# Three up tiles kept in SBUF instead of one, gate integers and eight products on GpSimd, and partition maxima by transposes

### Which function is being tuned?

```python
def act_qdq(x):                       # 16 bits, ONE scale for the whole tensor
    scale = jnp.maximum(jnp.max(jnp.abs(x)) / 32767.0, 1e-12)
    return jnp.clip(jnp.round(x / scale), -32768.0, 32767.0) * scale

def ffn(x, w_gate, w_up, w_down):     # the weights: 4 bits in blocks of 32
    x = act_qdq(x)
    up = act_qdq(x @ lpbq_dequant(w_up).T)
    gate = act_qdq(x @ lpbq_dequant(w_gate).T)
    sig = jnp.clip(jnp.round(jax.nn.sigmoid(gate) * 65536.0), 0.0, 65535.0) / 65536.0
    gate = act_qdq(gate * sig)
    o = act_qdq(gate * up)
    return o @ lpbq_dequant(w_down).T
...
h = h + attn(layernorm(h))
h = h + ffn(layernorm(h), w_gate, w_up, w_down)
```

### What does the change do?

- Three up tiles are kept in SBUF: 6, 7 and 8. ScalarE copies their eighteen banks (before: six). Tile 7 goes partly into the place of the inputs, so its last four banks wait for its whole product. The second up pass makes six tiles. The products are taken in the order 8, 7, 0, 6, 1, 2, 3, 4, 5.
- GpSimd makes all gate integers (before: ScalarE one unit of a tile, VectorE the other).
- Eight of the products (the three-bank units with p = 1) are made by GpSimd, with both factors and the product as int32. All products are stored as int32 (before: float32). For tiles 0, 1 and 3 the gate factor's integers of the first unit are made by VectorE instead of ScalarE.
- The maxima over partitions at all barriers go by a transpose, a reduction, a diagonal and a product with ones on TensorE (before: only at the first; at the others by GpSimd's reduction over partitions). At the second barrier two, not three, of the low weight parts are made before the step size, and the third after it. At the third the transpose stands in TensorE's order between the third and the fourth bank of tile 0.

```diff
-KEPT = 2
+KEPT = (6, 7, 8)
+AGAIN = (0, 1, 2, 3, 4, 5)
+ORDER = (8, 7, 0, 6, 1, 2, 3, 4, 5)
+AHEAD_ON_DVE = (0, 1, 3)
...
-        gq = [WORK[:, k * U:(k + 1) * U].bitcast(I16) for k in (0, 1, 12, 8)]
-        sq = [WORK[:, (2 + k) * U:(3 + k) * U].bitcast(U16) for k in range(2)]
-        sg = [WORK[:, (4 + 2 * k) * U:(6 + 2 * k) * U] for k in range(2)]
-        up_kept = WORK[:, 8 * U:8 * U + M * FT].rearrange("p (m t) -> p m t", m=M)
-        g2q, uq = gq, [s.bitcast(I16) for s in sq]
+        gq = [WORK[:, k * U:(k + 1) * U].bitcast(I16) for k in range(4)]
+        sq = [WORK[:, (4 + k) * U:(5 + k) * U].bitcast(U16) for k in range(2)]
+        sg = [WORK[:, 6 * U:8 * U], WT[:, 0:2 * HID]]
+        kept6 = WORK[:, 8 * U:8 * U + M * FT].rearrange("p (m t) -> p m t", m=M)
+        kept7a = WORK[:, 8 * U + M * FT:8 * U + (M + 2) * FT].rearrange("p (m t) -> p m t", m=2)
+        kept7b = XQ[:, KEPT[0] * 4 * C:(KEPT[0] + 2) * 4 * C].rearrange("p (m t) -> p m t", m=M - 2)
+        kept8 = [s.rearrange("p (m t) -> p m t", m=3) for s in sg]
+        g2q = [WORK[:, 0:U].bitcast(I16), WORK[:, 2 * U:4 * U].bitcast(I32)]
+        uq = [WORK[:, U:2 * U].bitcast(I16), WORK[:, 4 * U:6 * U].bitcast(I32)]
...
+        GATES = [(*unit, 0) for unit in first_units()] + [(*unit, j) for j in range(1, NF) for unit in units(j, 2)]
+        def product_units():
+            parts = [[(0, 0, 3), (1, 3, 6)] for _ in ORDER]
+            parts[0] = [(0, 0, 1), (1, 1, 2), (0, 2, 3), (1, 3, 6)]
+            parts[-1] = [(0, 0, 3), (1, 3, 4), (0, 4, 5), (1, 5, 6)]
+            flat = [(p, a, b, j) for j, part in zip(ORDER, parts) for p, a, b in part]
+            return [(n, *unit) for n, unit in enumerate(flat)]
...
+        PRODUCTS = product_units()
+        def on_pool(n):
+            _, p, a, b, j = PRODUCTS[n]
+            return p == 1 and b - a == 3
+        def ahead_on_dve(n):
+            _, p, a, b, j = PRODUCTS[n]
+            return p == 0 and b - a == 3 and j in AHEAD_ON_DVE
+        def nth(n, kind):
+            return sum(kind(k) for k in range(n + 1))
+        def multiplied(n):
+            return (S["o_pool"], nth(n, on_pool)) if on_pool(n) else (S["o_dve"], n + 1 - nth(n, on_pool))
+        def quantised(n):
+            return (S["g2q_dve"], nth(n, ahead_on_dve)) if ahead_on_dve(n) else (S["g2q_act"], n + 1 - nth(n, ahead_on_dve))
+        def unit_of(j, m):
+            return next(n for n, p, a, b, t in PRODUCTS if t == j and a <= m < b)
+        def kept(j, a, b):
+            if j == KEPT[0]:
+                return [kept6[:, a:b, :]]
+            if j == KEPT[2]:
+                return [kept8[a // 3][:, a % 3:a % 3 + b - a, :]]
+            return [t for t in (kept7a[:, a:min(b, 2), :] if a < 2 else None, kept7b[:, max(a, 2) - 2:b - 2, :] if b > 2 else None)
+                    if t is not None]
...
...
+            def gate_integers(n, p, a, b, j):
+                if n >= 4:
+                    pool.wait_ge(S["g2_ready"], n - 3)
+                nc.gpsimd.tensor_scalar(gq[n % 4][:, 0:(b - a) * FT], gate(j, a, b), col("gate_factor"), None, ALU.mult
+                                        ).then_inc(S["gq_ready"], 1)
+            def gate_times_up(n, p, a, b, j):
+                pool.wait_ge(*quantised(n))
+                pool.wait_ge(S["uq_ready"], n + 1)
+                nc.gpsimd.tensor_tensor(gate(j, a, b).bitcast(I32), g2q[p][:, 0:(b - a) * FT], uq[p][:, 0:(b - a) * FT],
+                                        ALU.mult).then_inc(S["o_pool"], 1)
+            for k in range(4):
+                pool.wait_ge(S[f"h2_out{k}"], 16 * len(range(k, NALL, 4)))
+            pool.wait_ge(S["scal"], 1)
+            for unit in GATES:
+                gate_integers(*unit)
+            for unit in PRODUCTS:
+                if on_pool(unit[0]):
+                    gate_times_up(*unit)
...
+            def spread_maxima(n, a, b):
+                k = b - a
+                pe.wait_ge(S["loc"], n + 1)
+                nc.tensor.transpose(PSUM[0:k, MAX_BANKS[n], 0:P], amax[:, a:b], ident[:]).then_inc(S["xrow"], 1)
+                pe.wait_ge(S["xdiag"], n + 1)
+                nc.tensor.matmul(PSUM[:, MAX_BANKS[n], P:P + k], ones[0:k, :], xdiag[0:k, 0:k], start=True, stop=True).then_inc(S["xall"], 1)
...
+            spread_maxima(1, 1, 2)
             def up_max_free(j, m):
-                if later(j):
+                if isinstance(j, int) and j > KEPT[0]:
+                    pe.wait_ge(S["u_kept"], M * (j - 1 - KEPT[0]) + m + 1)
+                elif later(j):
                     if m % 3 == 0:
                         pe.wait_ge(S["u_max"], 2 * j - 1 + m // 3)
                 elif m < 4:
                 else:
                     pe.wait_ge(S["g_sb"], M * (NF - 1) + m + 1)
...
+            loop(pe, KEPT[0] + 1, lambda j: product(j, wuT, S["u_psum"], up_max_free))
+            for j in KEPT[1:]:
+                product(j, wuT, S["u_psum"], up_max_free)
+            def up_free(j, m):
+                t = AGAIN.index(j)
+                if t == 0:
+                    pe.wait_ge(S["u_kept"], M * 2 + m + 1)
+                    if m == 3:
+                        spread_maxima(2, 2, 4)
                 else:
-                    with pe.Fori(a, b) as j:
-                        product(j, wuT, S["d_psum"], lambda j, m: up_free(j, m, before))
+                    pe.wait_ge(S["uq_ready"], unit_of(AGAIN[t - 1], m) + 1)
+            for j in AGAIN:
+                product(j, wuT, S["d_psum"], up_free)
...
             pe.wait_ge(S["uq_ready"], NU)
-            pe.wait_ge(S["loc"], 4)
-            warm_up(WARM[3])
+            spread_maxima(3, 4, 5)
+            warm_up(WARM[3], ident, DECAY_BANK)
...
+            def sigmoid(n, p, a, b, j):
+                act.wait_ge(S["gq_ready"], n + 1)
+                if n >= 2:
                     act.wait_ge(S["sq_ready"], n - 1)
-                nc.scalar.activation(g, gq[q][:, 0:(b - a) * FT], ACT.Sigmoid, scale=col("gate_step")).then_inc(S["sg_ready"], 1)
-                if ahead:
-                    gate_integers(*ahead)
-                if not (isinstance(n, int) and n < 2):
+                nc.scalar.activation(sg[p][:, 0:(b - a) * FT], gq[n % 4][:, 0:(b - a) * FT], ACT.Sigmoid, scale=col("gate_step")
+                                     ).then_inc(S["sg_ready"], 1)
+            def sigmoid_integers(n, p, a, b, j):
+                if n >= 2:
                     act.wait_ge(S["g2_ready"], n - 1)
                 act.wait_ge(S["sg_ready"], n + 1)
-                nc.scalar.activation(r, g, ACT.Copy, scale=SIGQ).then_inc(S["sq_ready"], 1)
+                nc.scalar.activation(sq[p][:, 0:(b - a) * FT], sg[p][:, 0:(b - a) * FT], ACT.Copy, scale=SIGQ).then_inc(S["sq_ready"], 1)
+            def keep(j, a, b):
+                for m in range(a, b):
+                    act.wait_ge(S["u_psum"], M * (j + 1) if j == KEPT[1] and m >= 2 else M * j + m + 1)
+                    if j == KEPT[2]:
+                        act.wait_ge(S["sq_ready"], 2 * NF + 1 + m // 3)
+                    nc.scalar.copy(kept(j, m, m + 1)[0], PSUM[:, m:m + 1, :]).then_inc(S["u_kept"], 1)
             act.wait_ge(S["scal"], 1)
             for k in range(4):
                 act.wait_ge(S[f"h2_out{k}"], 16 * len(range(k, NALL, 4)))
...
+            sigmoid(*GATES[0])
+            for unit in GATES:
+                n, p, a, b, j = unit
+                if n + 1 < len(GATES):
+                    sigmoid(*GATES[n + 1])
+                sigmoid_integers(*unit)
+                if j == KEPT[1]:
+                    keep(j, 2 * p, 4 * p + 2)
+                elif j in KEPT:
+                    keep(j, a, b)
...
+            def factors(n, p, a, b, j):
+                if n >= 2:
+                    act.wait_ge(*multiplied(n - 2))
+                if not ahead_on_dve(n):
+                    nc.scalar.activation(g2q[p][:, 0:(b - a) * FT], gate(j, a, b), ACT.Copy,
+                                         scale=col("g2_factor")).then_inc(S["g2q_act"], 1)
+                if j in AGAIN:
+                    act.wait_ge(S["d_psum"], M * AGAIN.index(j) + b)
+                else:
+                    act.wait_ge(S["u_kept"], M * KEPT.index(j) + b)
+                at = 0
+                for up in [PSUM[:, a:b, :]] if j in AGAIN else kept(j, a, b):
+                    size = up.shape[1] * FT
+                    last = nc.scalar.activation(uq[p][:, at:at + size].rearrange("p (m t) -> p m t", t=FT), up, ACT.Copy,
+                                                scale=col("up_factor"))
+                    at += size
+                last.then_inc(S["uq_ready"], 1)
+            for unit in PRODUCTS:
+                factors(*unit)
...
-                    meanwhile()
-                if n:
-                    dve.wait_ge(S["tot"], n)
-            def step_sizes(what, k, n=1):
+                    meanwhile[0]()
+                k = (3, 1, 2, 1)[n]
+                dve.wait_ge(S["xrow"], n + 1)
```

(135 more changed lines are left out.)

38 lines of the change are left out of this document (5 added, 33 removed).

### Where does the old version spend its time?

The page is one execution under the profiler, slowest core; times in us unless marked ns, Lnnn a source line. Parts: engine busy times, 40 slices in busy tenths (PEclk is TensorE's granted clock), DMA queues, the critical chain, the costliest instruction groups (busy, mean ns, idle before and its releaser), DMA issues.

```text
span 537.3 us, 7326 instructions
## 1 busy us (share of the span) xinstructions
PE 483.5 (90%) x2364; PEld 291.4 (54%) x2364; DVE 453.9 (84%) x627; ACT 334.8 (62%) x440; POOL 172.0 (32%) x185
## 2 busy tenths in 40 slices
PE   8688399799999997689999899999989895999997
PEld 7554265465656557534444444444434342788886
DVE  2878989999999999499999989999979989555552
ACT  2454566586877554536555699998598876533430
POOL 0478587789898765184000000000000000000000
PEclk9889699999999999779999989999999898799999
DMA  8900010001011010100000000000000001134433
GB/s 327 422 1 0 1 41 20 20 20 41 20 40 40 21 39 20 41 1 0 0 0 0 2 0 0 0 1 0 1 0 0 0 0 39 40 119 139 134 123 112
DMA packets 11874, 24.49 MB, mean 46 GB/s; under 512 B 1221, under 2 KB 5957, under 8 KB 11466
## 3 DMA queue, kind: packets, MB, share of 16 engines
q1 hardware_dynamic: 11552, 24.12, 12.5%
q10 hardware_dynamic: 298, 0.09, 0.1%
HBM read 14.77 MB, written 9.44 MB: 45 GB/s over the span
## 4 chain that ended last, share of the span: by engine, by line
PE 34%; DVE 22%; ACT 4%; issue 2%; POOL 0%; DVEq 0%; ACTq 0%
PE PSUM L634 18%; PE PSUM L710 13%; DVE gmax L1314 6%; DVE BIG L1324 5%; DVE gmax L1286 2%; DVE gmax L1281 2%; ACT WORK L986 1%; DVE WORK L1331 1%; ACT WORK L990 1%; PE PSUM L565 1%; DVE gmax L1388 1%; PE PSUM L546 1%; PE PSUM L558 1%; DVE BIG L1148 1%; DVE BIG L1383 1%
## 5 line engine op out<-in xcount | busy, mean ns | idle before, releaser
L634 PE MATMUL PSUM<-XQ,WT 128*128 (+1 forms) x936 | 208.0, 385 | 10.8 <-ACT WORK L990 4.6
L634 PEld LDWEIGHTS PSUM<-XQ,WT 128*128 128x128 f16 x936 | 92.2, 99 | 126.2 <-issue 13.5
L516 PE MATMUL PSUM<-BIG 128*128 128x512 f32 x216 | 98.3, 593 | 3.1 <-POOL BIG L405 1.8
L710 PE MATMUL PSUM<-WT,XQ 128*128 128x256 f16 x648 | 72.2, 275 | 0.0
L710 PEld LDWEIGHTS PSUM<-WT,XQ 128*128 128x128 f16 x648 | 64.0, 99 | 8.1 <-issue 0.2
L469 POOL PARTITION_ALL_REDUCE tot<-amax x3 | 1.1, 360 | 202.6 <-DVE amax L1234 202.6
L516 PEld LDWEIGHTS PSUM<-BIG 128*128 128x128 f32 x216 | 39.6, 190 | 40.7 <-issue 37.8
L1148 DVE RECIPROCAL BIG<-BIG 128x512 f32<-128x512 f32 x18 | 60.0, 3331 | 0.0
L900 ACT COPY BIG<-PSUM 128x512 f32 (+1 forms) x54 | 31.6, 585 | 36.8 <-PE PSUM L634 36.8
L546 PE MATMUL PSUM<-BIG 128*128 128x256 f32 x144 | 41.0, 410 | 10.0 <-POOL BIG L432 9.9
L1015 ACT ACTIVATE WORK<-BIG,sc 128x1536 int16 (+1 forms) x17 | 26.8, 1575 | 34.1 <-DVE XQ L1425 34.0
(11 more groups left out here) (141 smaller groups left out, 751.5 us busy)
## 6 DMA issues: line engine op xcount, KB each, us to landing
h_scratch<-WORK SPq DMA_DIRECT2D x18, 256.0 KB, 2.0
XQ<-h_scratch SPq DMA_DIRECT2D x18, 256.0 KB, 2.7
out<-WORK SPq DMA_DIRECT2D x16, 256.0 KB, 2.2
XQ<-in_txt SPq DMA_DIRECT2D x1, 2560.0 KB, 22.8
BIG<-in_tokx SPq DMA_DIRECT2D x3, 768.0 KB, 6.5
BIG<-in_proj SPq DMA_DIRECT2D x1, 1024.0 KB, 14.5
XQ<-in_txt SPq DMA_DIRECT2D x1, 1024.0 KB, 16.2
BIG<-in_wg SPq DMA_DIRECT2D x1, 768.0 KB, 10.0
```

Source lines behind the costliest of these rows:

```text
L516: last = nc.tensor.matmul(PSUM[:, bank, :], projT[n][:, ih, oh * P:(oh + 1) * P], x[ih], start=(ih == 0), stop=(ih == CH - 1))
L634: last = nc.tensor.matmul(PSUM[:, m, :], wT[a][:, ih, m * P:(m + 1) * P], xq[:, bass.ds(j, 1), 2 * b:2 * b + 2, ih, :].rearrange("p j r t ...
L710: last = nc.tensor.matmul(PSUM[:, p, s * C:(s + 1) * C], op[p][b][:, m, s * P:(s + 1) * P], wdT[a][:, m, :], start=(m == 0 and k == 0), st ...
```

### How fast was the old version?

| stretch (us from the span's start) | stage | PE busy | DVE busy | ACT busy | POOL busy | granted clock |
|---|---|---|---|---|---|---|
| 260 to 300 | gate products, gate maximum | 40.00 of 40 | 39.54 | 21.86 | 0.00 | 1.00 |
| 300 to 315 | second barrier, at 307 to 309 | 12.43 of 15 | 13.16 | 11.96 | 0.35 | 0.89 |
| 360 to 400 | end of the up-maximum stage, third barrier at 388 | 38.07 of 40 | 35.35 | 31.86 | 0.37 | 1.00 |
| 400 to 440 | second up pass, products | 37.30 of 40 | 38.45 | 33.37 | 0.00 | 0.96 |
| 440 to 460 | its end, fourth barrier at 458 | 13.18 of 20 | 17.15 | 11.79 | 0.35 | 0.84 |
| 460 to 500 | down products | 40.00 of 40 | 22.47 | 17.98 | 0.00 | 0.95 |

### What did the forecast say?

The prediction took TensorE, ScalarE and VectorE as full in the up-maximum stage, TensorE alone setting 7.7 us a tile. Sum: 534.6 + 1.5 (second barrier) + 2 (third, fourth) - 1 (product stage) - 1 (VectorE) = 536 us, range 529.5 to 541.5.

### What happened to the run time?

Change in run time: +4.6%.

The changed kernel takes 560.49 us (median of four, 559.4 to 560.73) against 534.68 us before in the same comparison; the ratio is 1.0456, with a 95% interval of 1.0409 to 1.0503. It is clearly slower, outside the predicted range of 529.5 to 541.5 us.

A forecast was written before the change was run, and what follows sets the result against it.

The forecast's parts named there:

- the gate integers fit GpSimd well: Up-maximum stage: GpSimd takes 1.49 us a unit, freeing VectorE and ScalarE; TensorE alone still sets 7.7 us a tile.
- The product stage: Two TensorE tiles (15.5 us) go, but TensorE waits for ScalarE; end at 57 us against 58, gaining 1 us.
- GpSimd's products: Product stage: a multiply takes 2.9 us by its float32 one; with two ScalarE operations about 6 us a tile.
- tile 1's first banks: Product stage: they are freed about 26 us after the step sizes.
- four whole tiles of TensorE: Product stage: after the first banks are freed, four more tiles take 31 us and end at 57.
- The barriers: Second barrier 1.5 us later; barriers by transposes cost 1 us more each at the third and fourth.
- The end of the up-maximum stage: Last three tiles: the stage's end gains nothing, as added bank copies load ScalarE to about 8.8 us a tile.
- VectorE's relief: End of the up-maximum stage: the sum takes off 1 us for it.
- ScalarE's load: Last three up-maximum tiles: twelve further bank copies and tile 7's late ones bring it to about 8.8 us a tile.
- The prediction's other side: GpSimd int32 multiplies little over 1.5 us, product stage 3 to 4 us shorter, second barrier's delay absorbed: 531 us; faster 0.38.

### Why was the prediction wrong?

**The main cause.** Forecast were 536 us (529.5 to 541.5); the kernel took 560.49, 4.6% more than before. GpSimd takes 4.77 us for a three-bank unit of gate integers in the steady part of the up-maximum stage (4.69 in the mean). Two such units are 9.5 us a tile, where TensorE needs 7.74, so GpSimd sets the pace of the stage, which grew from 79.0 to 98.0 us: 19.1 of the 21.6 us between the two profiled executions. With only the form of that instruction changed, to two operations with two constants, a unit took 1.58 us in the mean, the stage 81.3 us and the kernel 542.58: 1.0% above the kernel before in the same comparison, and not 4.6%.

**The step that failed.** The prediction said that the gate integers fit GpSimd well at 1.49 us a unit. The number came from a row of the same engine, operation name, shape and types (1536 elements a partition, float32 to int16). That row was a minimum and a maximum with two constants; the change has one multiply by a value read from each partition. In the trace both are called the same, and only the source line and the `sc` among the inputs tell them apart. The price belongs to the form: with two operations and two constants 1.47 us, whatever the operations and the size of the results; with one operation and a constant 4.09; with one operation and a value per partition 4.16; with a value per partition and a constant 5.45. As this term was mis-sized threefold, GpSimd was named as an engine with room, and the range left out the case in which it is the slowest of four.

**A second cost that the prediction had at nothing.** It let GpSimd free VectorE, and had no term for what GpSimd's work does to VectorE's. In the changed kernel VectorE's product of gate and sigmoid takes 2.48 us each time beside these units, and 1.75 once they are over. In a run with four forms of the instruction by turns GpSimd needed only about 7 us a tile and was busy for 23.93 of 30 us, yet the stage took 95.5 us and the kernel 556.86: VectorE was busy for 30.00 of 30 us, as its product took 3.40 us beside a slow unit. So the loss does not go away once GpSimd's own time is below TensorE's.

**The product stage: right by two errors that cancel.** The prediction priced GpSimd's products at 2.9 us by the float32 multiply of two tensors, and a tile at about 6 us; they took 3.44 us in int32, and a tile 6.6 (units start at 417.90, 424.54 and 431.15 us). It had tile 1's first banks free 26 us after the step sizes; it was 28.2 (411.01 to 439.17). It then counted four whole tiles of TensorE, 31 us, where the chain has three and a half, 29.07 us, as it has before the change. So the end came at 57.2 us, for a forecast of 57, by luck in the size. The mechanism was right: two fewer tiles, 15.5 us of TensorE's work, bring only 0.8 us in this stage, since tiles 8, 7, 0 and 6 go at the pace of ScalarE and GpSimd before TensorE may write again.

**The barriers.** Forecast were 1.5 us at the second and 1 us each at the third and fourth; measured 1.4 and 1.3 at the second and third, and 0.6 from the fourth to the end.

**The end of the up-maximum stage.** The prediction said that this end gains nothing, and yet its sum took off 1 us there for VectorE's relief. With the gate integers in the fast form the stage is still 2.3 us longer than before (81.3 against 79.0). In that run VectorE waits 2.75 us for the copies of tile 7, whose last four banks are copied only after the whole product of the tile; its remaining work stands behind that in the chain. ScalarE's load, which the prediction named, is not it: ScalarE was busy for 22.37 of the 30 us over the kept tiles. The relief was real in the tiles before (VectorE 27.97 of 30 us, ScalarE 23.42), and bought nothing, since TensorE was full there (29.66), as the prediction had said.

**What the sum would have been.** In the run with the fast form the second barrier costs 1.4 us more than before, the third 1.3, the stretch from the fourth to the end 0.6, the maximum stage 2.3 and the product stage -0.8: 4.8 us in all, and the medians of that comparison differ by 5.7 us (542.58 against 536.9, ratio 1.0052 to 1.0157). So the rest of the change costs about 1% by itself, which would be near the upper end of the forecast's range; the form of one instruction costs the other 3.5%.

**The rival that was not named.** The prediction's other side was a faster GpSimd. The case that came was a slower one, and the rows gave no bound against it: none of them had the form in question.

**What stays open.** Why a value per partition or a single operation costs GpSimd three times as much is not shown; the eight forms that were timed give the prices only. Whether two values per partition would be as slow as one was not tried. How GpSimd and VectorE hold each other up is seen only in the lengths of their instructions; no run changed the order of the two alone.

### What carries over to other kernels?

Price an instruction on GpSimd by a row of its exact form: the number of operations and whether each takes a constant or a value per partition, beside shape and types. Where no row has that form, let the forecast's range hold the case in which the engine is three times slower, and compare that with the pace of the stage. When work moves onto an idle engine, compute its time per tile against the slowest engine's; it has room only if it stays below that by the dearest price in the range. For GpSimd beside a full VectorE that is not enough: add what VectorE's instructions with two inputs from SBUF lose beside it, here about as much again as they take alone (3.40 us for 1.74). To give a stage room on one engine helps nothing while another is full. Copies that are added for a later stage are paid for in the one where they are made, above all where a copy must wait for a whole tile.

### What did the runs show of the hardware?

- GpSimd, 128 x 1536, float32 to int16: 1.47 us with two operations and two constants, 4.09 to 4.16 with one operation, 5.45 with a value per partition and a constant. For 128 x 512 it is 0.62 us with two constants and 1.56 with one multiply by a value per partition; the first of these units run before any product of gate and sigmoid on VectorE, so the difference is there without it. VectorE takes 1.01 us for the multiply by a value per partition (line 1331 before). The Trainium skill, GPSIMD Engine Reference, section 4.1 Engine selection, calls operations with one input on GpSimd roughly line-rate. These runs agree for two constants only; for the other forms they differ, and the measurement decides.
- VectorE and GpSimd slow each other. In the changed kernel, beside GpSimd's one-operation units VectorE's product of two tensors from SBUF takes 2.48 us each time, and 1.75 once GpSimd is done:

```profile
387.23 2.48 DVE L1373 CUSTOM_DVE_ANT_0 BIG<-WORK 128x1536 f32<-128x1536 int16 x1 [0.61 <-ACT WORK L997]
...
394.19 1.75 DVE L1373 CUSTOM_DVE_ANT_0 BIG<-WORK 128x1536 f32<-128x1536 int16 x1
395.86 1.75 DVE L1359 TENSOR_REDUCE gmax<-XQ 128x1 f32<-128x1536 f32 x1
```

  VectorE's maxima, with one input, stay at 1.75 us throughout. Where GpSimd made four forms by turns, the product took 3.40 us beside a unit of 4.16 us. GpSimd's unit of one constant takes 4.71 us where all units are slow, and 4.09 where it was one of four forms; in the first kernel a product of VectorE is under way when a unit starts, in the second it has ended before. The fast form is not exempt: with two constants in every unit, a unit that started while a product was under way took 2.92 us instead of 1.47, and a product that started just after a unit 2.89 instead of 1.75. In all these pairs it is the instruction that starts second that takes longer. The Trainium skill, GPSIMD Engine Reference, section 1 Specifications, says that GpSimd shares its SBUF interfaces with VectorE and lists VectorE instructions with two SBUF inputs as contending; the trace agrees.
- In the changed kernel TensorE waits 10.33 us, while ScalarE and GpSimd work through the kept tiles 8 and 7, and then makes 36 matmuls in 9.95 us, against 7.74 for 36 in the up-maximum stage before. The granted clock is 0.50 for the first 4.12 us of them, the lower level of 1.2 GHz, and 1.00, 2.4 GHz, for the rest. No part of this stretch is in the chain of waits, which goes through ScalarE and GpSimd up to 439.17 us, and TensorE waits again, 3.34 us, before that.

```profile
425.88 9.95 PE L694 MATMUL PSUM<-XQ,WT 128*128 128x512 f16 x36 [10.33 <-ACT WORK L1041]
...
439.17 6.18 PE L694 MATMUL PSUM<-XQ,WT 128*128 128x512 f16 x20 [3.34 <-ACT WORK L1041]
```
```profile
425.88:430.00 4.12, 4.12 (x10) 1.50 (x11) 4.12 (x3) 1.99 (x2) 2.09 (x1) 0.50 0.00 0
430.00:435.83 5.83, 5.83 (x27) 2.45 (x25) 4.70 (x3) 5.13 (x4) 3.46 (x1) 1.00 0.00 0
```
